# Three edits to a factorization-and-tower kernel: VectorE's loop entry, the place of a field copy, and the output layer

### What does this kernel compute?

```
e = stack of 39 table lookups                      # [2048, 39, 16]
def cin(x0, xk, W, b):                             # one interaction layer
    return relu(einsum('bhd,bmd,shm->bsd', xk, x0, W) + b)
x1 = cin(e, e, W1, b1); x2 = cin(e, x1, W2, b2)    # 128 maps each, 16 dims
z = concat([x1.sum(-1), x2.sum(-1), dense_ctx])    # [2048, 272]
h = relu(z @ W_top1 + b_top1)                      # 512
h = relu(h @ W_top2 + b_top2)                      # 256
y = h @ W_top3                                     # [2048, 1]
```

### What was edited?

There are three edits.

- VectorE's loop over tiles 1 to 14 begins at the start of a block of 256 instruction slots, before and after. Before, the gap up to that place was jumped over by a branch; after, it is filled with empty instructions that the engine runs through.
- The copy of the first half of `act_fields` in the third quarter of a tile is made in slab 2 of the quarter rather than in slab 3, in both cases after ScalarE's third group.
- The output layer for a block of 512 rows was two fp32 matmuls of a 128x1 weight column with the two halves of `h2`. Now VectorE multiplies the first half by its weight column, multiplies the second by its own and adds the first, and TensorE makes one fp32 matmul with a column of ones.

```diff
-LATER_AT = (3, 4)
+LATER_AT = (2, 4)
...
+            def join_h2(b):
+
+                first, second = h2_sb[:, b % 2, 0, :], h2_sb[:, b % 2, 1, :]
+                dve.wait_ge(h2_kept, C2 * b + 1)
+                nc.vector.tensor_scalar(out=first, in0=first, scalar1=wt3_sb[:, 0:1], scalar2=None,
+                                        op0=ALU.mult).then_inc(h2_weighted, 1)
+                dve.wait_ge(h2_weighted, b + 1)
+                dve.wait_ge(h2_kept, C2 * b + 2)
+                nc.vector.scalar_tensor_tensor(out=first, in0=second, scalar=wt3_sb[:, 1:2], in1=first,
+                                               op0=ALU.mult, op1=ALU.add).then_inc(h2_joined, 1)
...
+            nc.vector.memset(ones_column[:], 1.0).then_inc(column_made, 1)
...
             tile(0, first=True)
-            with nc.Fori(1, TILES - 1, engines=[dve.engine], hint_back_edge=True,
-                         head_slot={dve.engine: 0}) as t:
+            dve.addr_align(256, offset=0)
+            with nc.Fori(1, TILES - 1, engines=[dve.engine], hint_back_edge=True) as t:
                 tile(t)
...
                 keep_h1_low(b)
                 if b < 2:
                     keep_p2_low(b + 2)
+                if b:
+                    join_h2(b - 1)
+            join_h2(BLOCKS - 1)
...
             pe.wait_ge(w1_low_made, 1)
+            pe.wait_ge(column_made, 1)
...
-                for k in range(C2):
-                    pe.wait_ge(h2_kept, C2 * b + k + 1)
-                    last_one = nc.tensor.matmul(turned[0:1, b % 2, :], wt3_sb[:, k:k + 1], h2_sb[:, b % 2, k, :],
-                                                start=(k == 0), stop=(k == C2 - 1))
-                last_one.then_inc(y_made, 1)
+                pe.wait_ge(h2_joined, b + 1)
+                nc.tensor.matmul(turned[0:1, b % 2, :], ones_column[:], h2_sb[:, b % 2, 0, :],
+                                 start=True, stop=True).then_inc(y_made, 1)
```

More of the change, by code:

```diff
@@ L222, in dlrm_tower @@
         ident = sb("ident", [P, P])
+        ones_column = sb("ones_column", [P, 1])
         first_pairs = folded[0:REST, 0, 0:QCOLS]
@@ L340, in dlrm_tower @@
         h2_kept = sem("h2_kept")
+        h2_weighted = sem("h2_weighted")
+        h2_joined = sem("h2_joined")
+        column_made = sem("column_made")
         y_made = sem("y_made")
```

### What did one profiled run look like?

The page is one execution under the profiler, slowest core; times in us unless marked ns, Lnnn a source line. Parts: engine busy times, 40 slices in busy tenths (PEclk is TensorE's granted clock), DMA queues, the critical chain, the costliest instruction groups (busy, mean ns, idle before and its releaser), DMA issues.

```text
span 2194.0 us, 45095 instructions
## 1 busy us (share of the span) xinstructions
PE 2106.7 (96%) x9089; PEld 1687.0 (77%) x9089; DVE 1929.3 (88%) x5264; ACT 1882.2 (86%) x6628; POOL 1224.1 (56%) x1186
## 2 busy tenths in 40 slices
PE   0799999999999999999999999999999999999998
PEld 0587888888788878878887887878888788887875
DVE  1688999999999999999999999999999999998983
ACT  1597998899898989989898998989998899897984
POOL 7746466474656646564664656466574646654220
PEclk9999999999999999999999999999999999999999
DMA  3789899898989989898998989898998989898780
GB/s 101 156 170 198 159 198 194 186 193 173 208 166 205 188 184 197 171 202 172 201 189 187 196 169 203 170 207 180 193 197 170 197 173 210 175 197 173 140 148 1
DMA packets 173705, 389.32 MB, mean 177 GB/s; under 512 B 32437, under 2 KB 57893, under 8 KB 173337
## 3 DMA queue, kind: packets, MB, share of 16 engines
q0 software_dynamic: 94560, 273.84, 68.6%
q1 hardware_dynamic: 78520, 113.00, 16.9%
q10 hardware_dynamic: 434, 0.79, 0.1%
HBM read 99.01 MB, written 7.35 MB: 48 GB/s over the span
## 4 chain that ended last, share of the span: by engine, by line
PE 84%; DMA 7%; ACT 4%; issue 2%; POOL 2%; DVE 1%; SPq 0%; ACTq 0%; POOLq 0%; DVEq 0%
PE parts L1230 23%; PE parts L1232 23%; PE parts L1231 23%; DMA lanes<-scaled 7%; PE x_sum L1194 5%; ACT scaled L791 3%; PE x_sum L1189 3%; PE x_sum L1190 2%; PE x_sum L1191 2%; POOL rows L585 2%; PE x_sum L1177 1%; PE parts L1262 0%; PE turned L1160 0%; DMA one<-spread_from 0%; PE parts L1263 0%
## 5 line engine op out<-in xcount | busy, mean ns | idle before, releaser
L1230 PE MATMUL parts<-w_high,x_high 128*128 128x512 f32 (+1 forms) x2560 | 1046.3, 409 | 11.6 <-ACT scaled L791 5.3
L1085 DVE SCALAR_TENSOR_TENSOR lanes<-parts,act_fields,lanes 128x128 f32<-128x128 f32 x3328 | 947.1, 341 | 116.7 <-PE parts L1232 111.0
L1231 PE MATMUL parts<-w_low,x_high 128*128 128x512 f32 (+1 forms) x2560 | 988.6, 386 | 3.7 <-issue 3.7
L1232 PE MATMUL parts<-w_high,x_low 128*128 128x512 f32 (+1 forms) x2560 | 989.6, 387 | 0.0
L791 ACT ACTIVATE scaled<-parts,act_fields 128x128 f32<-128x128 f32 x3072 | 874.0, 402 | 116.3 <-PE parts L1232 94.1
L791 ACT ACTIVATE lanes<-parts,act_fields 128x128 f32<-128x128 f32 x3072 | 864.1, 421 | 92.3 <-PE parts L1232 71.6
L585 POOL DMA_INDIRECT rows<-tbl,idx x651 | 742.9, 1141 | 198.7 <-issue 191.1
L1230 PEld LDWEIGHTS parts<-w_high,x_high 128*128 128x128 f32 x2560 | 482.0, 188 | 145.8 <-issue 19.4
L1231 PEld LDWEIGHTS parts<-w_low,x_high 128*128 128x128 f32 x2560 | 482.1, 188 | 117.5 <-issue 30.3
L1232 PEld LDWEIGHTS parts<-w_high,x_low 128*128 128x128 f32 x2560 | 481.2, 188 | 100.9 <-issue 3.9
L614 POOL DMA_DIRECT2D lanes<-scaled x256 | 244.3, 954 | 533.4 <-ACT scaled L791 494.5
(11 more groups left out here) (121 smaller groups left out, 844.0 us busy)
## 6 DMA issues: line engine op xcount, KB each, us to landing
lanes<-scaled POOLq DMA_DIRECT2D x256, 768.0 KB, 9.4
lanes<-lanes POOLq DMA_DIRECT2D x256, 256.0 KB, 7.3
other<-spread_from SPq DMA_DIRECT2D x189, 234.0 KB
one<-spread_from SPq DMA_DIRECT2D x128, 234.0 KB
rows<-tbl,idx POOLq DMA_INDIRECT x651, 2.3
rest<-rest_high SPq DMA_DIRECT2D x126, 64.0 KB
other<-spread_from SPq DMA_DIRECT2D x63, 66.0 KB
rest<-rest_low SPq DMA_DIRECT2D x63, 64.0 KB
```

Source lines behind the costliest of these rows:

```text
L1085: nc.vector.scalar_tensor_tensor(out=into, in0=part, scalar=scale, in1=into if made else b2_rows[:], op0=ALU.mult, op1=ALU.add).then_inc(t ...
L1230: nc.tensor.matmul(into, high, w2_high[:, w], start=True, stop=False)
L1231: nc.tensor.matmul(into, high, w2_low[:, w], start=False, stop=False)
L1232: nc.tensor.matmul(into, low, w2_high[:, w], start=False, stop=True).then_inc(parts_made, 1)
```

### How long did it take before?

| | before |
|---|---|
| time, median of 3 | 2196.06 us (2194.4 to 2197.3) |
| profiled execution, its own time | 2195.82 us |
| its span | 2194.0 us |
| TensorE matmuls busy | 2106.7 us (96%) |
| VectorE busy | 1929.3 us (88%) |
| ScalarE busy | 1882.2 us (86%) |
| GpSimd busy | 1224.1 us (56%) |
| granted TensorE clock, mean | 0.997 |
| chain that ended last | PE 84%, DMA 7%, ACT 4%, issue 2%, POOL 2%, DVE 1% |

### What was expected?

The prediction took TensorE's stream of matmuls to bound the kernel. Gains of 2 us (loop entry), 0 (field copy) and 1.4 (output layer) took 2196.06 to about 2192.6 us, range 2188.5 to 2198.5.

### Faster or slower?

Change in run time: +0.45%.

The changed kernel takes 2206.01 us (median of 5, 2205.43 to 2207.96) against 2196.06 us of the kernel before (median of 5, 2194.4 to 2199.22): a ratio of 1.0045, 95% interval 1.003 to 1.006. It is slower by 10 us, outside the predicted range. The profiled execution took 2207.96 us, with a span of 2206.0 us.

What follows compares the result with a forecast made beforehand.

Steps and rivals of the forecast that it cites:

- TensorE bounds the kernel: Whole kernel: TensorE's stream of matmuls sets the time; an edit is worth what it takes from a wait TensorE feels.
- VectorE's stand-still at the entry reaches it: Loop entry: VectorE stands still for 5.3 us and TensorE loses 4.1 us of it, so up to 4.1 can return.
- The slack it saw in VectorE: Loop entry: VectorE had over 1 us of slack, used to put the gain at some 2 us.
- the empty instructions would take about half of the old gap: Loop entry: 0 to 255 empty instructions, unpriced, assumed to take 2.7 us, leaving some 2 us of gain.
- The case named as the strongest on the other side: Loop entry: nearly 250 empty instructions at some 50 ns hold VectorE 12 us; end about 2201 us; no separate chance given.
- the entry is paid once and not in each turn: Loop entry: TensorE's 4.1 us loss happens once, not at each of the loop's turns.
- the field copy's new place is worth nothing: Third quarter of a tile: moving the 0.48 us copy from slab 3 to slab 2 counts for 0 us.
- the output layer in one pass gains about 1.4 us: Tower: half a block's output layer costs 0.9 us; savings over two blocks, the second partly absorbed, about 1.4 us together.
- 0.55 us were forecast: End of the tower: after the last hidden half at 2189.40, work ends about 2191.0 rather than 2191.55.

### Why was the prediction wrong?

The main cause is the filled gap ahead of VectorE's loop. Where the branch had left VectorE standing still for 5.3 us, once, the 229 empty instructions hold it for 11.4 us, and TensorE's wait for it grew from 4.1 to 10.3 us. The smaller cause is that the loop head (the loop's first instruction) now stands one instruction slot later, which costs VectorE 0.28 us in each of 14 turns. With the empty instructions alone put into the kernel before, and the loop head where it was, the kernel took 2204.04 us against 2196.66, 7.4 us more; with the loop head alone moved by one slot it took 2200.19 against 2197.14, 3.05 us more; and with the old entry, the branch, put back into the changed kernel it took 2196.49 against 2197.14. So about 7 of the 10 us go to the empty instructions and about 3 to the slot; one further kernel gives the first a smaller share, which is left open below.

**That TensorE bounds the kernel, and that VectorE's stand-still at the entry reaches it.** Right. VectorE's gap went from 5.3 to 11.4 us, and TensorE's wait for it from 4.1 to 10.3 us: the 6.1 us added were felt in full. The slack it saw in VectorE, over 1 us, was there in both: 1.2 and 1.1 us.

**That the empty instructions would take about half of the old gap, 2.7 us, and so leave some 2 us of gain.** This step failed, and it turned the sign. It was a middle value between two unknowns, the number of instructions and the price of one. There are 229, and 256 more of them lengthened the gap from 11.35 to 24.05 us, 49.6 ns each. Their 11.4 us are more than twice the branch's gap. The case named as the strongest on the other side, nearly 250 at some 50 ns, was almost exactly what happened at the entry; the 2201 us forecast for it fell 5 us short, as the loss in the turns was not in it. With 5.3 us for the branch and 49.6 ns for an empty instruction, the two are equal at 107; at that price, an even chance for any number from 0 to 255 makes the branch the better choice more often than not. The number could have been counted from the program, and the prediction did not count it. The sum had a slip as well: with a slack of 1.2 us, a gap of 2.7 us leaves TensorE a wait of 1.5 us, so 2.6 of the 4.1 us would come back and not 2. That alone changes little.

The Trainium skill, "Advanced Engine Details and Errata", section Control Flow Timing, gives an unconditional branch about 51 ns. The record of the branch in the trace of the kernel before agrees, with 53 ns, but the loop's first instruction did not start until 5.37 us after the branch, a hundred times as long. The Trainium skill, "Runtime: NRT & Kernel Launch", section Instruction fetch mechanics, says that a taken branch to code outside the current window of two pages has to wait for a fetch. A stall at the branch agrees with that, but this jump goes only to the start of the next block of 256, and no trace here shows the fetch itself, so this rule is not shown to be the cause.

**That the entry is paid once and not in each turn.** The wait at the entry came once, as forecast, but the new entry also cost something in each turn, which the prediction put at nothing. The alignment came to stand ahead of the instruction that sets the loop counter, so the loop began at slot 1 of its block of 256 rather than at slot 0. One product of pairs moved from slot 511 to slot 512, the start of another block, and VectorE then stood still for 0.28 us ahead of it in every turn. TensorE lost 0.20 us a tile in the changed kernel's profile. With the loop head alone moved, the profile shows the same gaps, 0.27 to 0.29 us, and a tile took 127.53 us instead of 127.36; with the empty instructions kept and the head back at slot 0 the gaps were gone and a tile took 127.29 us.

The Trainium skill, "Runtime: NRT & Kernel Launch", section Instruction fetch mechanics, says that instructions come in blocks of 256 and that crossing into a new one is mostly hidden. The records that the traces hold of single instructions agree for the kernel before: ahead of slot 512 the sequencer paused for some 0.36 us, but a register instruction stood there, behind a product of 0.69 us that was already running, and no gap is seen. With the product itself in that slot the same pause shows as a gap of 0.28 us. The records show such a pause at slot 128 too, in the middle of a block: there the empty instructions start 0.40 us apart instead of 0.047.

**That the field copy's new place is worth nothing.** Right. Tiles 2 to 14 took 1654.6 to 1654.8 us in three profiles with the copy in slab 2 and the loop head at slot 0, and 1655.67 and 1654.59 us in the two with the copy in slab 3. What ScalarE saved in slab 3 it spent in a longer wait for the accumulating DMA, 1.88 instead of 1.09 us in the quarter that was looked at.

**That the output layer in one pass gains about 1.4 us.** Right in size as far as it can be seen. From the last tile's add to `p_t` (one such add comes in each tile) to the end of the span, the five profiles with it took 85.08 to 86.26 us, 85.87 on average, and the three without it 86.89 to 87.24, 87.07 on average: 1.2 us. Its parts were less well placed: at the very end, from the last hidden half kept to the last matmul's end, 0.55 us were forecast and 0.13 came (2.15 to 2.02 us), so most of the gain came earlier in the tower. In the measured times copy and output layer together gave 0.65 us less than the kernel before, with an interval (0.9988 to 1.0006) that holds both zero and 1.4 us.

**What stays open.** With the empty instructions, the copy and the output layer together and the loop head at slot 0, the median was only 3.0 us over the kernel before (ratio 1.0016, 1.0007 to 1.0025), where the parts would give 6 to 7. Beside the 2196.49 us of the changed kernel with the old entry, its 2200.11 us put the empty instructions at 3.6 us instead of 7.4. Its profile shows the full loss at the entry: from tile 0's add to `p_t` to tile 1's, over the loop's entry, it takes 139.77 us against 133.26 with the old entry. The loop's exit with tile 15, timed by the same adds, varies from 133.71 to 136.24 us among the eight profiles, in no order that follows the edits, and may have hidden part of it; this was not settled.

### What carries over to other kernels?

Before a jump over a gap is replaced by empty instructions, count them: here one cost 49.6 ns and the jump 5.3 us once, so the jump wins from about 107 on. After any edit near an aligned loop, look at which instruction takes the aligned slot, and in the timeline for a gap that ends with "issue" at the same instruction in each turn; here one register instruction ahead of the loop moved everything behind it by a slot and cost 3 us. It is cheap to have an instruction in such a slot that the sequencer handles while the engine is busy. Where a cost is a count times a price, get the count from the program rather than from the middle of its range.

### What did the hardware show that I had not expected?

TensorE pays for a gap twice. The granted clock in the first stretches of 4 us after the restart, from the view that sums busy time by stretch (stretch, its length, busy time and count of PE, PEld, DVE, ACT and POOL, granted clock, DMA share, GB/s), in the kernel before:

```profile
214.00:218.00 4.00, 3.23 (x7) 1.95 (x8) 4.00 (x14) 0.00 (x0) 1.83 (x2) 0.70 0.52 86
218.00:222.00 4.00, 4.00 (x17) 3.27 (x17) 3.03 (x8) 3.23 (x12) 0.00 (x0) 0.87 0.00 0
222.00:226.00 4.00, 4.00 (x20) 3.30 (x19) 3.86 (x12) 4.00 (x15) 3.33 (x4) 1.00 0.64 123
```

and in the changed one:

```profile
222.00:226.00 4.00, 2.99 (x6) 1.83 (x6) 4.00 (x14) 0.00 (x0) 0.00 (x0) 0.50 0.02 6
226.00:230.00 4.00, 4.00 (x14) 3.16 (x13) 2.05 (x5) 2.32 (x9) 0.00 (x0) 0.67 0.00 0
230.00:240.00 10.00, 10.00 (x46) 8.33 (x45) 9.78 (x28) 9.40 (x34) 5.50 (x6) 1.00 0.74 138
```

After the 4.1 us wait the clock fell for part of the next 8 us and was back at 2.4 GHz by 222 us. After the 10.3 us wait TensorE restarted at 1.2 GHz (0.50), and was back by 230 us. Matmuls of 512 columns began 0.43 us apart there instead of 0.23. From its restart to its first matmul of 384 columns TensorE took 4.69 us in the kernel before and, for the same matmuls, 5.68 us in the changed one, 1.0 us more. With the 6.2 us by which its wait grew and the 0.28 us of the first turn's new gap, this makes 7.5 of the 7.62 us by which the time from tile 0's add to `p_t` to tile 1's grew in the changed kernel's profile.

The second surprise is how often VectorE's sequencer, the part that hands the instructions to the engine, pauses. In the kernel with 255 more empty instructions these start 47 ns apart, but 0.40 us apart at the slots 128, 256 and 384, counted from the start of the block in which they begin, so there it paused three times for some 0.35 us. With the loop head at slot 1, the product that came to stand in slot 384 also started 0.15 us later after the instruction ahead of it, in each turn, and no gap is listed for it.
